# Conditional MoE layer on one core: a new order of work on ScalarE, VectorE and TensorE around the sort of tokens, and of one load

## The diff under test

In the first stage ScalarE's step splits x first, copies the transposed rows next, and does both routed experts after that. The load of the third chunk's transposed rows is issued before the last chunk's stores. VectorE makes the scales of the whole conditioned input after the one-hot groups and not before them. The inversion products stand one by one between halves of the shared products. The routed loop starts a round with `r_down` and ends it with the transposes of x, and reads four expert numbers a round where it read three.

```diff
--- before.py
+++ after.py
@@ -399,6 +399,10 @@
             sp.wait_ge(condT_stored[1], 16)
             load_condT(1, 1, early_condT(1))
             load_x(0)
+            sp.wait_ge(cond_ready, TT)
+            sp.wait_ge(condT_stored[0], 16 * 2)
+            sp.wait_ge(condT_half, 1)
+            load_condT(2, 0, early_condT(2))
             cond_chunk(A_HALF - 1, 1, more=False)
             sp.wait_ge(largest_ready, 4)
             sp.dma_start(c_dram.rearrange("(p o) -> p o", o=1), col(largest, C_ALL)).then_inc(c_all_stored, 16)
@@ -412,9 +416,7 @@
                 sp.wait_ge(actT_ready, c + 1 if c + 2 < EARLY else c + 2)
                 load_condT(c + 2, c % 2, early_condT(c + 2))
 
-            sp.wait_ge(cond_ready, TT)
-            for c in range(2):
-                next_condT(c)
+            next_condT(1)
             for c in range(EARLY):
                 if c + 4 < EARLY:
                     next_condT(c + 2)
@@ -719,31 +721,29 @@
                 for s in range(2):
                     high_x(2 * i + s + 1, 1 - s)
                     cond_step(i, s)
+            def routed_step(i, s, more=True):
+                c = 2 * i + s
+                if more:
+                    high_x(c + 1, 1 - s)
+                cond_T(c - 1, i - 1 + s, 1 - s)
+                for e in range(2):
+                    high_routed(2 * c - NC + e)
+                if not more:
+                    high_condT(0, 0, C_EARLY, early=True)
+                cond_rows(i, s)
+
             high_x(NC // 2 + 1, 1)
+            cond_T(NC // 2 - 1, A_HALF // 2 - 1, 1)
             act.wait_ge(scale_ready, 3)
-            high_routed(0)
-            cond_T(NC // 2 - 1, A_HALF // 2 - 1, 1)
-            high_routed(1)
+            for e in range(2):
+                high_routed(e)
             cond_rows(A_HALF // 2, 0)
-
-            def routed_step(i, s):
-                high_routed(4 * i - NC + 2 * s)
-                high_x(2 * i + s + 1, 1 - s)
-                high_routed(4 * i - NC + 2 * s + 1)
-                cond_step(i, s)
-
             routed_step(A_HALF // 2, 1)
             with act.Fori(A_HALF // 2 + 1, A_HALF - 1) as i:
                 for s in range(2):
                     routed_step(i, s)
             for s in range(2):
-                high_routed(E_RT - 4 + 2 * s)
-                if s == 0:
-                    high_x(NC - 1, 1)
-                high_routed(E_RT - 3 + 2 * s)
-                if s:
-                    high_condT(0, 0, C_EARLY, early=True)
-                cond_step(A_HALF - 1, s)
+                routed_step(A_HALF - 1, s, more=s == 0)
 
             cond_T(NC - 1, A_HALF - 1, 1)
 
@@ -1095,9 +1095,6 @@
             link(nc.vector.tensor_copy(lo_f[:], lo_i[:]))
 
 
-            scales(4, C_ALL, C_ALL + 1)
-            result_scales(SH_REST, C_ALL, SH_UP, SH_DN)
-            result_scales(ROUTED, C_ALL, RT_UP, RT_DN)
 
 
             def places(i, first=False):
@@ -1114,6 +1111,9 @@
             places(0, first=True)
             with dve.Fori(1, NG // 2) as i:
                 places(i)
+            scales(4, C_ALL, C_ALL + 1)
+            result_scales(SH_REST, C_ALL, SH_UP, SH_DN)
+            result_scales(ROUTED, C_ALL, RT_UP, RT_DN)
             dve.wait_ge(tile_row_ready, 1)
             for n in (0, 2):
                 nc.vector.tensor_copy(tile_e[:, :, n:n + 2], TILE_E[0:1, n:n + NJ_ALL].rearrange("p (i m) -> p i m", m=2))
@@ -1330,10 +1330,10 @@
                                       start=(k == 0 and n == 0), stop=(k == HK - 1 and n == 2))
                     last.then_inc(up_ready, 1)
 
-            def shared_down(i, s, first=False):
+            def shared_down(i, s, first=False, rows=range(NT)):
                 c = 2 * i + s
                 pe.wait_ge(hid_ready, c + 1)
-                for t in range(NT):
+                for t in rows:
                     if not first:
                         pe.wait_ge(shared_ready, NT * c - NT + t + 1)
                     for em in range(EM):
@@ -1354,22 +1354,23 @@
             tile_expert_product()
             shared_down(0, 1)
             shared_up(1, 1)
+            shared_down(1, 0)
             inversion_products(0)
-            shared_down(1, 0)
+            shared_up(2, 0, blocks=range(2))
             inversion_products(1)
+            shared_up(2, 0, blocks=range(2, EM))
             inversion_products(2)
-            shared_up(2, 0)
+            shared_down(1, 1, rows=range(1))
             inversion_products(3)
+            shared_down(1, 1, rows=range(1, NT))
             inversion_products(4)
-            shared_down(1, 1)
+            shared_up(2, 1, blocks=range(2))
             inversion_products(5)
+            shared_up(2, 1, blocks=range(2, EM))
             inversion_products(6)
-            shared_up(2, 1, blocks=range(2))
+            shared_down(2, 0, rows=range(1))
             inversion_products(7)
-            shared_up(2, 1, blocks=range(2, EM))
-            shared_down(2, 0)
-
-
+            shared_down(2, 0, rows=range(1, NT))
 
             def r_transpose_x(j, i, s, first=False):
                 pe.wait_ge(xg_loaded[s], 16 * (i + 1))
@@ -1382,7 +1383,7 @@
             def r_experts(i):
 
                 return nc.values_load_multi_w_load_instructions(
-                    tile_e[0:1, bass.ds(i, 1), 0:3].rearrange("p a m -> p (a m)"), engines=(mybir.EngineType.PE,), min_val=0, max_val=E_RT - 1,
+                    tile_e[0:1, bass.ds(i, 1), 0:4].rearrange("p a m -> p (a m)"), engines=(mybir.EngineType.PE,), min_val=0, max_val=E_RT - 1,
                     skip_runtime_bounds_check_because="a count of experts, cut off at the last one by the vector engine")[1]
 
             def r_up(j, s, e, first=False):
@@ -1418,34 +1419,47 @@
             pe.wait_ge(w_split, SPLITS)
             pe.wait_ge(sorted_ready, 1)
             pe.wait_ge(gelu_ready, EM * EARLY)
-            def r_pair(i, first=False, more=True):
+            def r_round(i, first=False):
 
                 e = r_experts(i)
                 for s in range(2):
                     j = 2 * i + s
-                    r_transpose_mid(j, s, first and i == 0)
-                    r_up(j + 1, 1 - s, e[s + 1], first and i == 0 and s == 0)
-                    if more:
-                        r_transpose_x(j + 3, i + 1 + s, 1 - s)
-                    if first and i == 0 and s == 0:
-                        pe.wait_ge(shared_ready, NT * EARLY)
-                    r_down(j, s, e[s], first and i == 0)
+                    r_down(j, s, e[s], first)
+                    r_transpose_mid(j + 1, 1 - s, first and s == 0)
+                    r_up(j + 2, s, e[2 + s])
+                    r_transpose_x(j + 4, i + 2, s)
 
             for s in range(2):
                 r_transpose_x(s, 0, s, first=True)
             shared_down(2, 1)
-            r_up(0, 0, r_experts(0)[0], first=True)
+            e = r_experts(0)
+            r_up(0, 0, e[0], first=True)
             r_transpose_x(2, 1, 0)
+            r_transpose_mid(0, 0, first=True)
+            r_up(1, 1, e[1], first=True)
+            r_transpose_x(3, 1, 1)
+            pe.wait_ge(shared_ready, NT * EARLY)
             for i in range(2):
-                r_pair(i, first=True)
-            with pe.Fori(2, NJ_2 - 1) as i:
-                r_pair(i)
-            r_pair(NJ_2 - 1, more=False)
-
-            e = r_experts(NJ_2)
+                r_round(i, first=(i == 0))
+            with pe.Fori(2, NJ_2 - 2) as i:
+                r_round(i)
+
+            e = r_experts(NJ_2 - 2)
+            r_down(NJ - 5, 0, e[0])
+            r_transpose_mid(NJ - 4, 1)
+            r_up(NJ - 3, 0, e[2])
+            r_transpose_x(NJ - 1, NJ_2, 0)
+            r_down(NJ - 4, 1, e[1])
+            r_transpose_mid(NJ - 3, 0)
+            r_up(NJ - 2, 1, e[3])
+            e = r_experts(NJ_2 - 1)
+            r_down(NJ - 3, 0, e[0])
+            r_transpose_mid(NJ - 2, 1)
+            r_up(NJ - 1, 0, e[2])
+            r_down(NJ - 2, 1, e[1])
             r_transpose_mid(NJ - 1, 0)
             shared_up(EARLY // 2, 0, blocks=range(1))
-            r_down(NJ - 1, 0, e[0])
+            r_down(NJ - 1, 0, e[2])
             shared_up(EARLY // 2, 0, blocks=range(1, EM))
             pe.wait_ge(rrow_ready, NJ)
             with pe.Fori(EARLY // 2, A_HALF - 1) as i:
```

## What the kernel has to compute

```python
# x: (64, 64, 512) float32, idx: (64,) adapter of each row of the batch
H     = x @ W.T
delta = ((x @ A[idx].T) @ Bm[idx].T) * s[idx]          # adapters of rank 16
xc    = H + delta                                      # conditioned rows, 4096 x 512
shared = sum_e gelu(xc @ Wsh_up[e]) @ Wsh_down[e]      # 2 experts, inner size 256
p      = softmax(xc @ W_router)                        # 16 experts
gate   = p at the two largest, else 0
routed = sum_e (gelu(xc @ Wrt_up[e]) * gate[:, e]) @ Wrt_down[e]
out    = x + shared + routed
```

## Where the time went without the edit

| | |
|---|---|
| median of 3 runs | 745.32 us (742.05 to 746.18) |
| time of the profiled execution | 750.71 us |
| its span | 748.7 us |
| mean granted TensorE clock | 0.94 |
| TensorE busy | 667.6 us (89%) |
| VectorE busy | 455.2 us (61%) |
| ScalarE busy | 327.6 us (44%) |
| GpSimd busy | 225.8 us (30%) |
| data moved | 135.67 MB, 181 GB/s |

### One profiled run, no edit

The page is one execution under the profiler, slowest core; times in us unless marked ns, Lnnn a source line. Parts: engine busy times, 40 slices in busy tenths (PEclk is TensorE's granted clock), DMA queues, the critical chain, the costliest instruction groups (busy, mean ns, idle before and its releaser), DMA issues.

```text
span 748.7 us, 13753 instructions
## 1 busy us (share of the span) xinstructions
PE 667.6 (89%) x4116; PEld 438.1 (59%) x4117; DVE 455.2 (61%) x900; ACT 327.6 (44%) x480; POOL 225.8 (30%) x288
## 2 busy tenths in 40 slices
PE   5998998878878878788899999999999999999895
PEld 2556555544544745555666666666666667656462
DVE  2778998655556289853444544444454453688775
ACT  1242325444445656256455555545455554333230
POOL 1000000000000236247333333333333322777772
PEclk9998998878879899799999999999999999999998
DMA  6779963222212424216555455555555545999967
GB/s 256 301 266 320 397 239 110 98 90 87 85 56 84 140 90 141 85 33 218 159 155 151 141 148 155 146 143 148 157 142 147 159 127 213 375 310 353 369 201 255
DMA packets 49764, 135.67 MB, mean 181 GB/s; under 512 B 6160, under 2 KB 6288, under 8 KB 47312
## 3 DMA queue, kind: packets, MB, share of 16 engines
q1 hardware_dynamic: 38304, 97.93, 35.6%
q0 software_dynamic: 11440, 37.50, 18.4%
HBM read 86.38 MB, written 49.02 MB: 181 GB/s over the span
## 4 chain that ended last, share of the span: by engine, by line
PE 47%; DVE 17%; POOL 11%; issue 10%; DMA 8%; ACT 4%; SPq 0%; ACTq 0%; POOLq 0%; DVEq 0%
PE bank L1395 13%; PE bank L1414 13%; POOL rtw L608 8%; PE bank L1379 4%; PE bank L1259 4%; DMA act_in<-xT 4%; DVE lot_max L908 4%; PE bank L1276 3%; PE bank L1404 3%; PE bank L1329 2%; DVE rtw L937 2%; PE bank L1251 2%; DVE x_max L949 2%; ACT rtw L641 1%; DMA region<-xc_dram,slot_idx 1%
## 5 line engine op out<-in xcount | busy, mean ns | idle before, releaser
L1131 DVE SCALAR_TENSOR_TENSOR region<-bank,scale,region 128x512 f16<-128x512 f32 x79 | 59.2, 751 | 132.2 <-ACT region L811 132.2
L1395 PE MATMUL bank<-rtw,region 128*128 x948 | 117.3, 273 | 0.0
L1414 PE MATMUL bank<-rtw,tmp 128*128 x474 | 115.2, 379 | 0.3 <-DVE tmp L1139 0.3
L1395 PEld LDWEIGHTS bank<-rtw,region 128*128 128x128 f16 x948 | 89.3, 98 | 15.5 <-issue 1.5
L1329 PE MATMUL bank<-act_in,shw 128*128 128x256 f16 x768 | 91.5, 280 | 6.2 <-POOL act_in L542 4.0
L1342 PE MATMUL bank<-shw,hid 128*128 128x512 f16 x384 | 88.9, 390 | 8.1 <-DVE rtw L1195 4.6
L574 POOL DMA_INDIRECT region<-xc_dram,slot_idx x79 | 77.1, 976 | 61.3 <-POOL slot_idx L571 61.3
L1329 PEld LDWEIGHTS bank<-act_in,shw 128*128 128x128 f16 x768 | 76.4, 101 | 20.8 <-POOL act_in L542 4.6
L608 POOL DMA_INDIRECT rtw<-r_dram,row_idx x64 | 72.4, 1130 | 27.3 <-issue 18.6
L818 ACT ACTIVATE region<-bank,un_dn 128x512 f32<-128x512 f32 x79 | 54.3, 687 | 57.5 <-PE bank L1414 53.7
L807 ACT ACTIVATE tmp<-bank,un_up 128x256 f32<-128x256 f32 x79 | 37.4, 473 | 80.3 <-PE bank L1395 80.3
(11 more groups left out here) (158 smaller groups left out, 943.9 us busy)
## 6 DMA issues: line engine op xcount, KB each, us to landing
r_dram<-region SPq DMA_DIRECT2D x79, 256.0 KB
rtw<-rt_w SPq DMA_DIRECT2D x16, 1024.0 KB, 7.5
act_in<-xT SPq DMA_DIRECT2D x16, 512.0 KB, 4.2
xc_dram<-rows SPq DMA_DIRECT2D x16, 512.0 KB, 5.0
xcT_dram<-hid SPq DMA_DIRECT2D x16, 512.0 KB, 2.9
rtw<-x_rows SPq DMA_DIRECT2D x16, 512.0 KB, 4.5
rtw<-xcT_dram SPq DMA_DIRECT2D x13, 512.0 KB
out<-rtw SPq DMA_DIRECT2D x9, 512.0 KB
```

What stands on the lines that cost most here:

```text
L1131: nc.vector.scalar_tensor_tensor(xgT[s][:, 1], R_XT[s][:].rearrange("p (k t) -> p k t", k=HK), col(scale, C_ALL).bitcast(F32), xgT[s][:, 0 ...
L1395: last = mm(R_UP[s][:, 0:D], xgT[s][:, xp, k, :], rtw[:, bass.ds(e, 1), w0:w0 + D].rearrange("p a d -> p (a d)"), start=(k == 0 and n == 0 ...
L1414: last = mm(R_DN[s][:], midT[s][:, xp, m, :], rtw[:, bass.ds(e, 1), w0:w0 + H].rearrange("p a h -> p (a h)"), start=(m == 0 and n == 0), s ...
```

## Expected

With the weight halves fitting before the rows are due, TensorE should pace the conditioning steps, while the late scale delays the sort. Sum: 745.3 - 23 (conditioning) + 8 (sort) + 1 (routed loop) = 731 us, range 720 to 742.

## Timing with the edit

Run time went down by 7.7%.

The changed kernel took 688.44 us (median of 4 runs, 685.43 to 692.08) beside 745.75 us before (742.05 to 749.36): a ratio of 0.9234, 95% interval 0.9168 to 0.930. The prediction had 731 us, 720 to 742.

The account below looks back on a forecast made before the run.

Parts of the forecast that it names:

- The conditioning stage: Second half of conditioning: ScalarE's new order returns 21 of the 23.6 us TensorE waits for the copy into `hid`.
- the clock's term: Conditioning stage: 2 us more gained from a better granted clock, making -23 with the returned waits.
- The sort stage: Global scale behind all one-hot building ends near 325, holding ScalarE and products 6 and 7; routed stage starts 8 us later.
- The early fetch: Third chunk's early fetch: its gain is swallowed by the sort stage's wait for the global scale; no size given.
- the same cycle, cut elsewhere: Routed loop: its new order is the same cycle, with no gain counted for the new cut.
- a fourth expert number: Routed loop: a fourth register in each round adds 1 us.

## Looking back

### Why the prediction was wrong: both gains too small, one of them not seen

The main cause of the measured outcome (745.8 to 688.4 us) is ScalarE's order in the conditioning steps. With that order alone the kernel took 700.1 us beside 748.7. The routed loop's new round is the second: with it alone, 727.8 beside 748.7 us. The late scale took about 10 us of this back.

**The conditioning stage: mechanism right, the clock's term mis-sized.** The prediction said that ScalarE copies the transposed rows to `hid` too late, as a weight half that waits for VectorE stands ahead of the copy, and that the new order frees TensorE of 21 of its 23.6 us of waits. It did: up to the last transposes TensorE's idle time fell by 21.9 us. But for the granted clock the prediction added 2 us, with no working. The stage fell by 50.9 us (251.2 to 200.3), and 29.0 of them are TensorE's busy time (214.0 to 185.0) for the same products, 27 of them in the three groups of products behind the eight waits: that term was 27 to 29. (Runs with the old code of this stage differ by up to 4.8 us in its length, which leaves this far above 2.) A wait of 3.9 us was followed by the router and the adapter products at the lower clock, 3.43 and 3.56 us from start to start where they take 1.70 and 1.81 us at the full one, and over the eight steps the clock cost somewhat more than the waits. The clock granted from 129 to 200 us was 0.79, and the router and adapter products beside the waits showed 3.60 and 3.76 us where earlier steps of the same trace had 1.85 and 1.96: the size of the term could be read there. That the clock was part of the loop and no symptom was shown by filling the waits with 3.1 us of idle products a step: 25 us more work, and the kernel went from 748.7 to 731.2 us, with the clock at 0.95 and TensorE's busy time in the stage no longer than before (214.2 us). "The default state is throttled, and activity releases the throttle", says the Trainium skill, TensorE: Matmul & The Clock Gate, Part 1; the run with idle products agrees (router 1.86 us behind them, 3.60 us behind a wait).

**The sort stage: mechanism right, somewhat too small.** The prediction said that the global scale, put behind all one-hot groups, stops ScalarE, through it the rest of an up product, and so the last two inversion products, and set the loss at 8 us; the stage lost 14.4. ScalarE waited 16.12 us and TensorE 10.27 us; the list of tokens came 89.6 us after the last conditioning transposes where it had come 77.5 us after them, 12 us later. Two sizes were off. The prediction let the one-hot groups end 2.7 us earlier, and the scale at 325, 73.8 us after the last transposes; the groups ended 0.8 us earlier (76.1 us after them, 76.9 before) and the scale came at 77.0. And the half up product behind the wait again ran at the lower clock (5.28 us for 2.79), which the sum had left out. The routed stage then began 16.7 us after the list, and not 14.4. With the scales alone put back the kernel took 678.2 us (745.2 for the kernel before beside it) and this stage 92.6 us in place of 106.3: 13.7 of the 14.4 us. The rest is inside the scatter of this stage, 91.3 to 96.1 us with the same old order.

**The early fetch: open.** The prediction saw the gain of loading the third chunk's transposed rows earlier swallowed by the wait for the scale. It was not run alone. TensorE's wait of 3.59 us for GpSimd ahead of an up product is gone in the changed kernel, but it is also gone (0.5 us at most) with ScalarE's order alone and the load in its old place, so the load need not have done it. With the scales put back, and so without the wait that was to swallow it, the stage (92.6 us) is no shorter than the shortest with the old order (91.3): no gain shows there either, and TensorE stands 5.5 us for VectorE's tile column in both kernels.

**The routed stage: the step that failed outright.** The prediction took the loop for "the same cycle, cut elsewhere" and added 1 us for a fourth expert number. The stage fell by 21.9 us (282.5 to 260.6), a round from 7.06 to 6.52 us. The cycle of products is indeed the same, but once in a round TensorE's instruction stream reads the numbers of the experts from memory. In the old order the reading stood behind a down product (1.46 us) and ahead of the transposes, which showed up to 0.33 us as "issue" a round, 9.1 us over 36 rounds: the sum has no term for this idle time, in which nobody waited for another engine. In the new order it stands behind an up product and the transposes of x, and a round of two tiles took 6.52 us. Three runs separate the terms: the new cut with three numbers (some tiles then take another expert's weights, at the same cost) brought the stage down by 15.1 us, four numbers in the old order by 16.6 us, both by 20.5 us. The reading itself has a row in every trace, and its median was 0.95 us in the kernel before, 0.51 us with four numbers in the old order, 0.77 us with three in the new cut and 0.33 us with both. So the fourth number, for which the prediction added 1 us, made the reading 0.44 us shorter, and the new place made it 0.18 us shorter; the prediction looked at neither. The 0.95 us stood in the trace before the change; that four numbers are read faster than three did not. Why they are, and why the place matters to the reading's own time, stays open.

The sum of the stages therefore has -51, +14, -22 and -3 where the prediction had -23, +8, +1 and nothing; the -3, in the last stage, is inside that stage's scatter.

### What to carry to other kernels

Where a wait of TensorE recurs, price the instructions behind it by rows from an undisturbed stretch of the same trace: the low clock behind a wait of 3.9 us doubled the next two groups, and over the stage cost 27 to 29 us beside 23.6 us of waits. When one engine's program holds a wait for a value that is needed late, ask what stands behind that wait in program order: moving a 1 us computation by 35 us cost 10 us through three engines. And an idle of a quarter of a microsecond put down to "issue" once a round is worth a look at the register read there: its row gives its time (0.33 to 0.95 us here), and another number of values or another place in the round can be tried for itself.

### What the runs showed of the hardware

- Reading four neighbouring 32-bit numbers into TensorE's registers was cheaper than reading three: a median of 0.51 us beside 0.95, and so 0.45 us a round (7.06 to 6.61 us), with the same instructions otherwise; 731.3 us beside 748.7 for the whole kernel. Where an up product and transposes are queued ahead of the reading, it took 0.33 us beside 0.77, and the difference was 5.4 us in the stage.
- Idle products can pay: about 25 us of them, placed in waits of 1.6 to 3.9 us, shortened the kernel by 2.3%, as the fp32 products behind them ran in half the time. The granted clock rose from 0.79 to 0.95. Where a wait was left behind the idle products (0.8 to 1.95 us, three times), the four adapter products behind it took 2.6 us together, between the two durations of 1.96 and 3.76 us.
